# Last chunk's tail of a state-space layer: its own PSUM banks and buffers for each block of rows, statistics read from PSUM

**Trace summary.** How to read it: one execution, slowest core, us unless ns; L and a number is a source line. 1 busy time by engine, 2 the same in 40 slices (tenths; PEclk the granted TensorE clock), 3 DMA queues, 4 the chain that set the end, 5 groups by cost and what they waited for, 6 DMA issues and landing times.

```text
span 1870.1 us, 38090 instructions; the slowest of 8 cores (1854.7 to 1870.1 us)
## 1 busy us (share of the span) xinstructions
PE 1404.7 (75%) x10593; PEld 792.8 (42%) x10593; DVE 1654.4 (88%) x1615; ACT 1354.3 (72%) x2449; POOL 1050.5 (56%) x1095
## 2 busy tenths in 40 slices
PE   6786677778787877788877778787887677666765
PEld 2343343334454444444544444444454444444432
DVE  6468999999999888989998989888999999999963
ACT  6488699997687787878677878778776665656622
POOL 2322588884567766876476877776362443344113
PEclk9889899998988988888989888898998787888788
DMA  9546455565433433333532343342412021111101
GB/s 165 91 74 122 74 91 94 104 110 109 83 63 60 78 68 68 74 74 66 116 63 41 72 85 70 62 95 45 86 35 58 15 60 32 29 36 33 52 1 45
DMA packets 93084, 131.00 MB, mean 70 GB/s; under 512 B 33108, under 2 KB 55892, under 8 KB 92884
## 3 DMA queue, kind: packets, MB, share of 16 engines
q0 software_dynamic: 34992, 73.84, 25.5%
q1 hardware_dynamic: 57892, 54.73, 10.0%
HBM read 179.30 MB, written 23.07 MB: 108 GB/s over the span
## 4 chain that ended last, share of the span: by engine, by line
PE 30%; DVE 23%; issue 18%; ACT 15%; POOL 10%; DMA 1%; DVEq 1%; ACTq 0%; POOLq 0%; SPq 0%
DVE hl L1276 14%; PE psY L792 6%; ACT da L1059 6%; PE psX L771 6%; PE psG L689 4%; PE psG L716 4%; PE psG L676 4%; DVE hm L1288 3%; DVE st L1229 3%; PE psG L754 2%; POOL lnb L486 2%; POOL cacc L489 2%; ACT L1059 2%; PE psG L728 1%; ACT L978 1%
## 5 line engine op out<-in xcount | busy, mean ns | idle before, releaser
L1276 DVE TENSOR_TENSOR_SCAN hl<-da,psX 128x512 bf16<-128x512 f32 x1024 | 1168.9, 1197 | 71.3 <-ACT da L1059 35.1
L1059 ACT ACTIVATE da<-dtt,pa 128x512 f32<-128x512 f32 x1024 | 721.5, 721 | 280.8 <-DVE hl L1276 276.6
L771 PE MATMUL psX<-diagB,wT 128*128 128x128 bf16 x4096 | 416.0, 234 | 345.4 <-DVE hl L1276 317.8
L771 PEld LDWEIGHTS psX<-diagB,wT 128*128 128x128 bf16 x4096 | 300.6, 104 | 511.5 <-issue 430.5
L1288 DVE TENSOR_TENSOR hm<-hl,crep 128x2048 bf16<-128x2048 bf16 x256 | 339.1, 1325 | 0.2 <-PE psY L792 0.2
L792 PE MATMUL psY<-hm,ident_sb 128*128 128x512 bf16 x1024 | 318.0, 441 | 1.5 <-DVE hm L1288 0.9
L676 PE MATMUL psG<-hT,win 128*128 128x512 bf16 x896 | 245.8, 424 | 8.1 <-ACT zst L978 4.2
L448 POOL TENSOR_TENSOR dtt<-dtt,sp 128x512 f32<-128x512 f32 x64 | 82.6, 1291 | 247.7 <-ACT sp L1043 243.0
L489 POOL TENSOR_TENSOR cacc<-cacc,lnb 128x512 f32<-128x512 f32 x144 | 203.4, 1413 | 21.7 <-POOL lnb L486 0.4
L486 POOL TENSOR_SCALAR lnb<-craw,wcol 128x512 f32<-128x512 f32 x144 | 134.1, 931 | 47.9 <-ACT tails L961 30.9
L778 PE MATMUL psX<-cb,ident_sb 128*128 128x1 bf16 x1536 | 153.9, 169 | 9.3 <-POOL cb L474 9.3
(11 more groups left out here) (144 smaller groups left out, 1794.7 us busy)
## 6 DMA issues: line engine op xcount, KB each, us to landing
win<-w_in POOLq DMA_DIRECT2D x112, 256.0 KB, 5.2
wdt<-w_dt POOLq DMA_DIRECT2D x64, 256.0 KB, 5.3
wxr<-w_x POOLq DMA_DIRECT2D x28, 512.0 KB, 6.6
xr<-x SPq DMA_DIRECT2D x20, 512.0 KB, 6.1
d_sz<-zst SPq DMA_DIRECT2D x64, 128.0 KB, 2.9
szl<-d_sz SPq DMA_DIRECT2D x64, 128.0 KB, 4.4
y<-fb SPq DMA_DIRECT2D x14, 512.0 KB, 3.5
d_yg<-ygs SPq DMA_DIRECT2D x48, 128.0 KB, 2.4
```

The source lines that it names most:

```text
L771: mm = e.matmul(psX[g % NX][:, q * 128:(q + 1) * 128], wT[:, p * CH + q * 128:p * CH + (q + 1) * 128], diagB[:, s * CH + q * 128:s * CH + ...
L1059: e.activation(da[:, b:b + CH], dtt[:, p * CH:(p + 1) * CH], AF.Exp, scale=pa[:, it * 16 + s:it * 16 + s + 1]).then_inc(ac_da.sem, ac_da.u ...
L1276: e.tensor_tensor_scan(hl[:, q * CH:(q + 1) * CH], da[:, b:b + CH], psX[g % NX][:, 0:CH], 0.0, ALU.mult, ALU.add).then_inc(v_ss.sem, v_ss. ...
```

**Starting point.**

| | us |
|---|---|
| median of 3 runs | 1869.47 |
| lowest, highest run | 1866.43, 1869.75 |
| span of the profiled execution (slowest core) | 1870.1 |
| VectorE busy (share of the span) | 1654.4 (88%) |
| TensorE busy | 1404.7 (75%) |
| ScalarE busy | 1354.3 (72%) |
| GpSimd busy | 1050.5 (56%) |

**Computes.**

```python
def mamba(v):                      # v: 2048 x 1024
    x, z = split(v @ W_in)         # 2048 columns each
    x = silu(conv1d(x, 4 taps))
    dt_in, B, C = split(x @ W_x)   # 1024, 16, 16 columns
    dt = softplus(dt_in @ W_dt + b_dt)
    # scan in time, 16 states per channel:
    # h = exp(dt*A)*h + dt*B*x ;  y = sum_s C*h + x
    return (y * silu(z)) @ W_out   # 2048 -> 1024 columns

x2 = x + layernorm(mamba(layernorm(x)))
y  = x2 + layernorm(layernorm(x2) @ W[idx] + b[idx])   # one of 8 weights
```

**Modification.** In the last chunk's tail each of the four blocks gets its own pair of PSUM banks (the three that rotated, and the five of the scans) and its own buffers. VectorE takes the first and the third statistics straight from PSUM. The normalized value and the residual are formed by one VectorE instruction for each half, `psum * rstd + x`, without the subtraction of the mean; the two missing constants of a row, `-mean * rstd` of the first and the third norm, are made by GpSimd in small columns, and ScalarE adds their sum in one pass before the store (the second norm subtracts its own mean, so the first constant drops out there). GpSimd's wide sums and ScalarE's copies of the two products are gone from this tail. VectorE, ScalarE and TensorE get a new, interleaved order of the blocks, and parts of the projections of blocks 1 and 2 are put among the last four scans.

```diff
         mb = sb("mb", [128, D], F32)
+        mbh = [mb[:, i * 512:(i + 1) * 512].bitcast(BF16) for i in range(2)]
         xr = sb("xr", [128, D], F32)
...
-            xrx = xr if c < LASTC or lt == 0 else (cacc if lt == 1 else wxf[lt - 2])
-            if c == LASTC and lt % 2 == 1:
-                return da[:, 0:D], xrx, dtt[:, 0:D], lnb, hl[:, 0:D], 1
-            return mb, xrx, fb, l2, l2T[:, 0:D], 0
+            if c == LASTC:
+                return (None, (xr, cacc, wxf[0], wxf[1])[lt], (fb, dtt, da[:, 0:D], da[:, D:2 * D])[lt],
+                        (l2, lnb, mbh[0], mbh[1])[lt], (l2T[:, 0:D], hl[:, 0:D], hl[:, D:2 * D], hl[:, 2 * D:3 * D])[lt],
+                        lt % 2)
+            return mb, xr, fb, l2, l2T[:, 0:D], 0
...
-            return v_tail if c == LASTC else po_tail
+            return po_tail
+        def ts(lt, k):
+            return (lt * 3 + k - 1) * 16
+        def tcol(k, lt):
+            return hcol[:, 192 + k * 4 + lt:193 + k * 4 + lt]
...
             for lt in range(4):
-                sync_out(e, LASTC, lt)
+                e.wait_ge(ac_fin.sem, ac_fin.of(lt))
+                t0 = LASTC * CH + lt * 128
+                e.dma_start(out=dy[t0:t0 + 128, :], in_=tail_set(LASTC, lt)[2][:, 0:D]).then_inc(
+                    st_out[lt % 2].sem, st_out[lt % 2].up(LASTC, lt))
             for p in range(2):
...
                     po_tail.sem, po_tail.up("out", c, lt))
+        def pool_shift(e, lt, k):
+            o = ts(lt, k)
+            e.wait_ge(ac_ln.sem, ac_ln.of("rstd", LASTC, lt, k))
+            e.tensor_scalar(tcol((k + 1) // 2, lt), hcol[:, o + 12:o + 13], hcol[:, o + 14:o + 15], -1.0, ALU.mult,
+                            ALU.mult).then_inc(po_tail.sem, po_tail.up("shift", lt, k))
...
                 pool_between(e, *cis(g))
-            for lt in range(5):
-                if lt < 4:
-                    pool_x2(e, LASTC, lt)
-                if lt > 0:
-                    pool_sum(e, LASTC, lt - 1)
+            for lt in range(4):
+                pool_shift(e, lt, 1)
+            for lt in range(4):
+                pool_shift(e, lt, 3)
+                e.wait_ge(po_tail.sem, po_tail.of("shift", lt, 3))
+                e.tensor_tensor(tcol(3, lt), tcol(1, lt), tcol(2, lt), ALU.add).then_inc(
+                    po_tail.sem, po_tail.up("shift", lt))
...
+        def last_bank(lt, n2):
+            i = 2 * lt + n2
+            return bank_of[("out", LASTC, lt, n2)] if i < 3 else (psX[i - 3] if i < 7 else psY)
+        def pe_l2t_last(e, lt):
+            l2x = tail_set(LASTC, lt)[3]
+            e.wait_ge(v_tail.sem, v_tail.of("norm2", LASTC, lt))
+            for h in range(2):
+                for d in range(4):
+                    o = (h * 4 + d) * 128
+                    mm = e.matmul(last_bank(lt, h)[:, d * 128:(d + 1) * 128], l2x[:, o:o + 128], ident[:],
+                                  start=(d == 0), stop=(d == 3))
+                mm.then_inc(pe_g.sem, pe_g.up("l2t", LASTC, lt, h))
         def pe_out_last(e, lt, n2, k0, k1):
-            if k0 == 0:
+            if k0 == 0 and 2 * lt + n2 < 3:
                 pe_open(e, "out", LASTC, lt, n2)
-            ps = bank_of[("out", LASTC, lt, n2)]
+            ps = last_bank(lt, n2)
             e.wait_ge(v_ss.sem, v_ss.of("gate", LASTC * NT + k1 - 1))
...
                 e.wait_ge(ac_g.sem, ac_g.of("l2t", c, lt, 1))
-            ps = pe_open(e, "ffn", c, lt, n2)
+            ps = last_bank(lt, n2) if c == LASTC else pe_open(e, "ffn", c, lt, n2)
             e.matmul(ps[:, 0:CH], ident[:], brep[:, n2 * 512:n2 * 512 + 512], start=True, stop=False)
...
                 pe_out_last(e, lt, n2, o % 7 * 2, o % 7 * 2 + 2)
+            if g >= NG - 4:
+                i = g - NG + 4
+                if i < 3:
+                    pe_out_last(e, (1, 1, 2)[i], (1, 1, 0)[i], (0, 8, 0)[i], (8, 15, 4)[i])
             if c > 0 and it in (1, 4, 7, 10) and s in (3, 4, 6, 7):
...
                 pe_ysum(e, g)
-            for lt in range(5):
-                if lt < 4:
-                    for n2 in range(2):
-                        pe_out_last(e, lt, n2, 14 if 2 * lt + n2 < 3 else 0, 16)
-                if lt > 0:
-                    for h in range(2):
-                        pe_l2t(e, LASTC, lt - 1, h)
-                    for n2 in range(2):
-                        pe_ffn(e, LASTC, lt - 1, n2)
+            for i in range(6):
+                pe_out_last(e, i // 2, i % 2, (14, 14, 14, 15, 4, 0)[i], 16)
+            pe_l2t_last(e, 0)
+            pe_out_last(e, 3, 0, 0, 16)
+            pe_out_last(e, 3, 1, 0, 16)
+            pe_l2t_last(e, 1)
+            for lt in range(4):
+                for n2 in range(2):
+                    pe_ffn(e, LASTC, lt, n2)
+                if lt < 2:
+                    pe_l2t_last(e, lt + 2)
...
             if n2 == 0:
-                if c == LASTC:
-                    if lt >= 2:
-                        e.wait_ge(po_tail.sem, po_tail.of("x2", c, lt - 2))
-                    elif lt == 1:
-                        e.wait_ge(v_ss.sem, v_ss.of("scan", NG - 1))
-                    else:
-                        e.wait_ge(po_tail.sem, po_tail.of("x2", c - 1, 3))
-                elif lt > 0:
+                if lt > 0:
                     e.wait_ge(po_tail.sem, po_tail.of("x2", c, lt - 1))
...
             key = ("ffn", c, lt, n2)
-            _, _, fx, _, _, p = tail_set(c, lt)
+            fx = tail_set(c, lt)[2]
             e.wait_ge(pe_g.sem, pe_g.of(*key))
             if n2 == 0:
-                if c == LASTC:
-                    if lt >= 2:
-                        e.wait_ge(st_out[p].sem, st_out[p].of(c, lt - 2))
-                    elif lt == 0:
-                        e.wait_ge(st_out[0].sem, st_out[0].of(c - 1, 3))
-                elif lt > 0:
+                if lt > 0:
                     e.wait_ge(st_out[0].sem, st_out[0].of(c, lt - 1))
                 elif c > 0:
                     e.wait_ge(st_out[0].sem, st_out[0].of(c - 1, 3))
             e.copy(fx[:, n2 * 512:n2 * 512 + 512], bank_of[key][:, 0:CH]).then_inc(ac_g.sem, ac_emptied(*key))
-        def ac_rstd(e, sg, key, o):
+        def ac_rstd(e, sg, key, o, sx=st):
             e.wait_ge(sg.sem, sg.of("var", *key))
-            e.activation(st[:, o + 15:o + 16], st[:, o + 13:o + 14], AF.Ln, bias=cone[:, 1:2]).then_inc(
+            e.activation(sx[:, o + 15:o + 16], sx[:, o + 13:o + 14], AF.Ln, bias=cone[:, 1:2]).then_inc(
                 ac_ln.sem, ac_ln.up("log", *key))
             e.wait_ge(ac_ln.sem, ac_ln.of("log", *key))
-            e.activation(st[:, o + 14:o + 15], st[:, o + 15:o + 16], AF.Exp, scale=-0.5).then_inc(
+            e.activation(sx[:, o + 14:o + 15], sx[:, o + 15:o + 16], AF.Exp, scale=-0.5).then_inc(
                 ac_ln.sem, ac_ln.up("rstd", *key))
+        def ac_l2t_last(e, lt):
+            l2Tx = tail_set(LASTC, lt)[4]
+            for h in range(2):
+                key = ("l2t", LASTC, lt, h)
+                e.wait_ge(pe_g.sem, pe_g.of(*key))
+                e.copy(l2Tx[:, h * CH:(h + 1) * CH], last_bank(lt, h)[:, 0:CH]).then_inc(ac_g.sem, ac_g.up(*key))
+        def ac_finish(e, lt):
+            fx = tail_set(LASTC, lt)[2]
+            e.wait_ge(v_tail.sem, v_tail.of("res", lt))
+            e.wait_ge(po_tail.sem, po_tail.of("shift", lt))
+            e.activation(fx[:, 0:D], fx[:, 0:D], AF.Identity, bias=tcol(3, lt)).then_inc(ac_fin.sem, ac_fin.up(lt))
...
                 ac_between(e, *cis(g))
-            for lt in range(5):
-                if lt < 4:
-                    for n2 in range(2):
-                        ac_out(e, LASTC, lt, n2)
-                if lt > 0:
-                    for h in range(2):
-                        ac_l2t(e, LASTC, lt - 1, h)
-                if lt < 4:
-                    ac_rstd(e, v_tail, (LASTC, lt, 1), 32)
-                    ac_rstd(e, v_tail, (LASTC, lt, 2), 32)
-                if lt > 0:
-                    for n2 in range(2):
-                        ac_ffn(e, LASTC, lt - 1, n2)
-                    ac_rstd(e, v_tail, (LASTC, lt - 1, 3), 48)
+            for what, lt in ((1, 0), (1, 1), (2, 0), (2, 1), (1, 2), ("T", 0), (2, 2), (1, 3), ("T", 1), (2, 3),
+                             ("T", 2), (3, 0), ("F", 0), ("T", 3), (3, 1), ("F", 1), (3, 2), ("F", 2), (3, 3),
+                             ("F", 3)):
+                if what == "T":
+                    ac_l2t_last(e, lt)
+                elif what == "F":
+                    ac_finish(e, lt)
+                else:
+                    ac_rstd(e, v_tail, (LASTC, lt, what), ts(lt, what), hcol)
...
             e.bn_aggr(st[:, o + 12:o + 14], st[:, o:o + 12]).then_inc(sg.sem, sg.up("var", *key))
+        def v_last_stats(e, lt, k):
+            o = ts(lt, k)
+            xrx = tail_set(LASTC, lt)[1]
+            for i in range(2):
+                if k == 2:
+                    e.wait_ge(v_tail.sem, v_tail.of("x2", lt, i))
```

(76 more changed lines are left out.)

**Forecast.** It let the busier engine plus the end bound the new tail: TensorE 36 us (VectorE close at 37), 8 behind it, 1 for interleaving, 45 instead of 73. That is 28 us less: 1842 us, range 1835 to 1852.

**After the run.** Run time went down by 1.7%.

| | before | after |
|---|---|---|
| median of 4 runs, us | 1869.61 | 1839.14 |
| lowest, highest | 1866.43, 1874.57 | 1835.89, 1840.77 |
| after / before, 95% interval | | 0.9826 [0.9808, 0.9844] |
| span of the profiled execution, us | 1870.1 | 1837.7 |
| tail: end of the last gate to the end of the span, eight cores, us | 72.4 to 73.0 | 41.2 to 41.3 |

What follows compares the result with a forecast made beforehand.

Steps and rivals of the forecast that it cites:

- That the tail is 72.8 us with nothing to overlap it: After the last gate, 1797.26 us, the scan loop is over; until the last store at 1870.1 nothing overlaps the 72.8 us.
- the eight GpSimd sums lay nearly all on the path: In the old tail, GpSimd's eight 1024-wide sums, 3.32 us each, were nearly all on the path, the last before the final store.
- The sixteen ScalarE copies: In the old tail, ScalarE's copies out of the projections' PSUM banks, which the change removes; no separate time was given.
- TensorE at about 36 us, then 8 for the end: New tail: TensorE takes 36 us; statistics 1.0, wait 0.79, residual 1.4, closing pass 1.1, hand-overs and store 3.0 follow, about 8.
- 30.7 of matmuls: TensorE after the gate: 67 projection and 72 feed-forward matmuls at 0.221 us each, 30.7 us.
- 5.5 for transposes and waits: TensorE in the new tail: transposes and waits for VectorE, estimated at 5.5 us on top of the matmuls.
- VectorE at about 37 us: VectorE's statistics, pairs, second norms and waits in the new tail take about 37 us, close to TensorE's 36.
- 34.0 of work and 3.2 of waits: VectorE in the new tail: twelve statistics of 1.6 us, eight pairs of 1.4, four second norms of 0.9; four waits of 0.79.
- 1 us for imperfect interleaving: New tail: 1 us added to 44 because TensorE and VectorE would not interleave perfectly, giving 45.
- the four waits that had been counted: VectorE in the new tail waits some four times, 0.79 us each, for ScalarE's two small steps.
- TensorE at the slower pace throughout, 1873 us: Rival, no chance of its own: 139 tail matmuls at 0.45 us take 63, with transposes and end 76; kernel 1873 us.
- the 2 to 5 us that were given for it: A single stretch of TensorE at the slower pace in the tail was said to cost only 2 to 5 us.

**Why the prediction held.**

The main cause of the 31.4 us that the tail lost is the pair of changes together: residual sums made by VectorE itself, and an order that then keeps it fed. Five kernels show it:

| tail, us (median of eight cores) | sums on GpSimd | sums on VectorE |
|---|---|---|
| old order | 72.7 (before) | 63.7, with only the sums moved; 61.7, with all new instructions |
| new order | 69.9 | 41.2 (after) |

Moving only the sums gained 8.9 us, changing the instructions but not the order 11, changing the order but leaving the sums on GpSimd 2.7, and both 31.4. The two alone do not add up to the pair: VectorE takes its work in the order of its program, and here the order kept it busy only where what it waits for was short. In all of these kernels VectorE is busy for 28 to 37 us of the tail; what differs is its idle time, 45 us before, 27 to 39 in the three between, and 10 after. A smaller part of the gain is TensorE's clock, which the table does not separate. After the change it was granted in full up to the last product; in the old tail two stretches at the lower clock cost about 1.6 us, measured with filler matmuls in TensorE's idle time, and at most about 2, estimated from the rows.

- *That the tail is 72.8 us with nothing to overlap it* was right, and so was the direction: 28 us less was forecast, 1842 us; 30.5 less in the median came, 1839.14.
- *That the eight GpSimd sums lay nearly all on the path* was wrong. Four did, by the chain of waits, and moving all eight to VectorE gained 8.9 us where eight on the path would have given 8 x (3.32 - 1.23) = 16.7. (The sixteen ScalarE copies, put down to the projections, were eight of the projections and eight of the feed-forward product.) The forecast did not suffer, because its sum was built up from the new tail and not by subtracting from the old.
- *TensorE at about 36 us, then 8 for the end* is the term that was wrong. The last product ended 33.5 us after the gate, not 36 (30.7 of matmuls was sound; no run shows the 5.5 for transposes and waits, in whose place 2.8 were left). Above all it did not set the end: without eight bias matmuls TensorE was done 1.7 us earlier and the tail was the same to 0.1 us. That the sum came near all the same is partly luck: TensorE ended at 33.5, and VectorE was free for the last block's statistics at 33.2.
- *VectorE at about 37 us* came out to the tenth, 36.96 us from the gate to the end of its last residual, but its parts did not: 34.0 of work and 3.2 of waits were counted, 31.1 of work and 5.9 of idle time measured, and that the two errors cancel is luck. VectorE does set the end: two added instructions of 1.44 us on it, ahead of block 2's third statistics, made the tail 1.45 longer. The sum that should have been written is this one: 37.0 for VectorE, 0.15 hand-over, 1.15 for ScalarE's closing pass, 3.0 for the store, 41.3. The prediction set the statistics, the wait and the residual of the last block behind TensorE's end, though VectorE's 37 already had them.
- *1 us for imperfect interleaving* was not needed as a term of its own: VectorE's idle time, 5.9 us, is inside its 37.0, although it is more than the four waits that had been counted.
- *TensorE at the slower pace throughout, 1873 us*, did not come: the granted clock was 1.00 from the gate to the last product, with 1.21 us its longest idle time. Nor did one such stretch cost the 2 to 5 us that were given for it: with block 0's product brought to full pace by filler matmuls, block 3's transposes came 1.6 us earlier in the old tail; the tail as a whole lost only 0.6, as the second slow stretch grew in that run.

What stays open is how few banks the new order could do with, how good an order made for sums on GpSimd would be, and what the second slow stretch cost; none of these was run.

**What to carry to other kernels.**

Sum up each engine's own work on the new path, with its waits, and let the latest engine set the end; put behind it only what that engine has not yet done. A hand-over to another engine in the middle of a block can cost more than its own time when an engine that takes its work in program order waits for it: shorten the hand-over and reorder together, and do not judge either by what it gains alone, here 8.9 and 2.7 us of 31.4. Where every core's start differs by more than the effect, measure the stage in the trace, from its first event to the end: here the tail after the change was the same to 0.1 us on eight cores, where whole runs differed by up to 4.9.

**What the runs showed of the hardware.**

- VectorE's instruction out of PSUM took as long with the residual added as without: two 512-wide pieces took 1.41 us as multiply alone and 1.41 as multiply and add. From SBUF the 1024-wide normalization, one instruction, took 0.81. The Trainium skill, "VectorE: DVE Perf Modes", section "Why PSUM operands drop a tier", gives single-input fp32 work one element per cycle from PSUM, where it can have two from SBUF; the two durations agree with that.
- After 6.10 us without a matmul (the new instructions in the old order) TensorE's granted clock was 0.51 of full in the ten microseconds that held block 0's transposes and product, that is the lower of its two levels, 1.2 GHz, nearly throughout; in the next ten, busy, it was 0.97. The Trainium skill, "TensorE: Matmul & The Clock Gate", part 1, says that the throttled state is the default and activity lifts it, which these rows agree with.
- With GpSimd's sums in the new order, one of the eight took 3.75 us on every core, the others 3.31 to 3.33. It is the one that started beside VectorE's 0.81 us normalization from SBUF; the sums beside statistics from PSUM were not longer. The Trainium skill, "GPSIMD Engine Reference", section 1, says that GpSimd shares its SBUF interfaces with VectorE, with contention when VectorE runs in a 2-port mode or reads two SBUF inputs. The row agrees with contention; no run was made for its cause.
